# Moving the quantising of feed-forward weights into the steps of a cross attention

### What is the reference?

```python
def fp4_quant_dequant(x):                      # blocks of 16 along the last dim
    scale = jnp.maximum(jnp.max(jnp.abs(xb), -1, keepdims=True) / 6.0, 1e-12)
    idx = jnp.searchsorted(_MID, jnp.abs(xb / scale))
    return (_GRID[idx] * jnp.sign(xb) * scale).reshape(shape)
x = x + gated_toeplitz(_layernorm(x))          # first stage
# cross attention, 16 heads of 8: 256 queries on 1601 keys per row
q, k = layernorm(q), layernorm(k)
out = softmax(q * SCALE @ k.T) @ v
x = x + out @ Wp + bp
# feed-forward with quantised inputs and weights (352 x 128)
gate, y = fp4_linear(x, w_gate), fp4_linear(x, w_up)
x = x + fp4_linear(silu(gate) * y, w_down)
```

### Which lines change?

The first stage no longer quantises the gate and up weights on either engine. VectorE does these steps at steps 14 to 17 of the attention, behind the step's pairs; GpSimd does its share ahead of its other work of step 17. VectorE's down steps, ahead of all steps before, go to steps 27 to 31; GpSimd's share, at step 14 before, goes to step 37. Their work and its waits are as before.

```diff
@@ stage_first
-        QUANT = {8: (0,), 9: (1, 2), 10: (3,), 12: (5,)}
...
-                for n in range(QSTEPS):
-                    weights.quantise_up_pool(pool, quantizer, n)
...
-                    for step in QUANT.get(m, ()):
-                        weights.quantise_up(dve, quantizer, step)
@@ constants of the cross attention
-DOWN_AT = KT + 1
+UP_STEPS = {14: (0,), 15: (1, 2), 16: (3,), 17: (5,)}
+UP_AT = 17
+DOWN_STEPS = {27: (0,), 28: (1, 2), 29: (3,), 30: (4,), 31: (5,)}
+DOWN_AT = 37
@@ stage_cross, VectorE
-                for k in range(QSTEPS):
-                    late.weights.quantise_down(dve, late.quantizer, k)
...
+                    for k in UP_STEPS.get(step, ()):
+                        late.weights.quantise_up(dve, late.quantizer, k)
+                    for k in DOWN_STEPS.get(step, ()):
+                        late.weights.quantise_down(dve, late.quantizer, k)
@@ stage_cross, GpSimd
                 for step in range(first, last):
+                    if step == UP_AT:
+                        for k in range(QSTEPS):
+                            late.weights.quantise_up_pool(pool, late.quantizer, k)
                     if step == DOWN_AT:
                         for k in range(QSTEPS):
                             late.weights.quantise_down_pool(pool, late.quantizer, k)
```

### What does the profiler show before the change?

The page is one execution under the profiler, slowest core; times in us unless marked ns, Lnnn a source line. Parts: engine busy times, 40 slices in busy tenths (PEclk is TensorE's granted clock), DMA queues, the critical chain, the costliest instruction groups (busy, mean ns, idle before and its releaser), DMA issues. The chain is left out here.

```text
span 332.4 us, 9044 instructions; the slowest of 8 cores (328.0 to 332.4 us)
## 1 busy us (share of the span) xinstructions
PE 285.9 (86%) x3003; PEld 137.4 (41%) x3003; DVE 219.5 (66%) x449; ACT 213.8 (64%) x363; POOL 85.2 (26%) x157
## 2 busy tenths in 40 slices
PE   7748887879969999999989899988998887989874
PEld 2315766544633343333334333323535343554343
DVE  0266665359988889887867997799323889237332
ACT  1253954366448878878886787877886365643744
POOL 5005817415660103010002252235000114004100
PEclk9996999799999999999999999999999997999999
DMA  6999232222032222000000000000000000000001
GB/s 148 296 279 306 99 103 93 107 100 102 0 102 79 108 103 106 8 3 0 2 2 2 5 0 2 2 2 1 3 2 2 0 3 1 2 0 4 2 1 32
DMA packets 6812, 18.39 MB, mean 55 GB/s; under 512 B 928, under 2 KB 3056, under 8 KB 6768
## 3 DMA queue, kind: packets, MB, share of 16 engines
q1 hardware_dynamic: 6272, 17.65, 16.1%
q10 hardware_dynamic: 496, 0.16, 0.2%
HBM read 15.91 MB, written 1.90 MB: 54 GB/s over the span
## 5 line engine op out<-in xcount | busy, mean ns | idle before, releaser
L1244 DVE TENSOR_REDUCE mpart<-slot 128x2 f32<-128x802 f32 x128 | 122.1, 989 | 18.5 <-PE slot L1011 16.6
L1193 ACT ACTIVATE pT<-slot 128x1024 f32<-128x1024 f32 (+1 forms) x78 | 78.1, 1023 | 14.4 <-PE slot L1023 13.6
L1011 PE MATMUL slot<-Kst,Qu 64*128 64x401 f16 x256 | 43.5, 336 | 8.2 <-ACT pT L1193 4.5
L1040 PE MATMUL acc<-pT,v 128*9 128x256 f32 (+1 forms) x624 | 47.9, 381 | 0.0
L1023 PE MATMUL slot<-Qs,Kst 64*128 64x256 bf16 (+1 forms) x416 | 40.9, 273 | 2.7 <-DVE mpart L1244 1.4
L1011 PEld LDWEIGHTS slot<-Kst,Qu 64*128 64x128 bf16 x256 | 13.9, 93 | 39.6 <-issue 37.6
L1193 ACT ACTIVATE kU<-slot 128x1024 f32<-128x1024 f32 (+1 forms) x26 | 26.6, 1024 | 3.4 <-PE slot L1023 2.9
L1023 PEld LDWEIGHTS slot<-Qs,Kst 64*128 64x128 f16 (+1 forms) x416 | 14.6, 95 | 29.3 <-issue 26.5
L1919 DVE TENSOR_REDUCE c_nmax<-lring 128x2 f32<-128x256 f32 (+1 forms) x32 | 15.8, 546 | 5.1 <-PE lring L1594 5.0
L1799 ACT ACTIVATE Kst<-lring 128x256 f32<-128x256 f32 (+1 forms) x32 | 13.8, 490 | 5.5 <-PE lring L1594 5.5
L168 POOL TENSOR_TENSOR kn<-kU,krs 128x512 f32<-128x512 f32 (+1 forms) x8 | 8.3, 1032 | 34.3 <-DVE tscale L500 22.0
(11 more groups left out here) (377 smaller groups left out, 493.8 us busy)
## 6 DMA issues: line engine op xcount, KB each, us to landing
Kst<-kscr SPq DMA_DIRECT2D x32, 200.1 KB
xnat<-in_x_rows_dram SPq DMA_DIRECT2D x4, 512.0 KB, 12.7
xcols<-in_x_cols_dram SPq DMA_DIRECT2D x4, 512.0 KB, 18.2
ctxT<-in_ctx_cols_dram SPq DMA_DIRECT2D x2, 800.5 KB, 10.6
kscr<-khl SPq DMA_DIRECT2D x4, 400.2 KB
wt<-in_weights_dram SPq DMA_DIRECT2D x1, 576.0 KB, 18.0
cm<-in_const_mats_dram SPq DMA_DIRECT2D x1, 512.0 KB, 17.8
wp<-in_wp_dram SPq DMA_DIRECT2D x2, 256.0 KB, 6.4
```

Of the source, the lines that this page charges most:

```text
L1011: ins = mm(slot("PAIR", n)[:, o, 0:UCOL], Qu[b][64 * o:64 * o + 64, 2 * q + i, P * half:P * half + P], keys.Kst[b][64 * o:64 * o + 64, 2 * ...
L1040: ins = mm(acc[32 * i:32 * i + HD + 1, 0:L], keys.v9[b][0:r, kt, 4 * q + i, :], pT[s % PBUF][0:r, i % 2, L * (i // 2):L * (i // 2) + L], s ...
L1193: activation(pT[s % PBUF][0:r, :, :], slot("SCORES", s)[0:r, :, :], ACT.Exp).then_inc(exp_done, 1)
L1244: v.tensor_reduce(mpart[gr % 2][:, half, 2 * i:2 * i + 2, c], slot("PAIR", n)[:, :, 0:UCOL], AX.X, ALU.max)\
```

### How long did it take before?

| | before |
|---|---|
| median of 3 runs | 331.81 us (330.45 to 332.25) |
| profiled execution | 334.7 us, span 332.4 us |
| TensorE busy | 285.9 us (86%) |
| VectorE busy | 219.5 us (66%) |
| ScalarE busy | 213.8 us (64%) |
| GpSimd busy | 85.2 us (26%) |
| first stage | to about 64 us |
| cross attention, granted clock of 80 to 260 us | 1.00 |

### What did the forecast say?

TensorE was taken to set the pace in the cross attention's steady part, with GpSimd's short split holding all up. Terms: +4.2 + 0.5 + 0.5 - 0.5 = +4.7, less 0.5 won back: 331.8 + 4.2 = 336.0 us, range 332.0 to 338.5.

### Faster or slower?

The edit cost 3.0% of the run time.

The changed kernel takes 342.35 us (340.98 to 344.89, 4 runs) against 331.77 us before (330.45 to 332.25, 4 runs): a ratio of 1.030, 95% interval 1.025 to 1.035, so 8 to 12 us slower. The forecast was 336.0 us with 338.5 us as its upper end. Some executions of every kernel run some per cent slower with a lower granted clock on the cores of a die, and the times in this document leave them out.

What follows compares the result with a forecast made beforehand.

Steps and rivals of the forecast that it cites:

- The wait: Third group's split in the cross attention: GpSimd's 4.5 us down-weight share delays it, so TensorE stands about 4.2 us at the transposes.
- Little slack later to win it back: After the third group's transposes: TensorE has little slack to recover the lost time; 0.5 us was booked as won back.
- VectorE's overflow: Attention steps 14 to 17 (2.6 us) and 27 to 31 (2.4 us): work exceeds VectorE's slack by about 0.5 us each.
- The 0.5 us credited to the shorter first stage: First stage: VectorE loses 2.6 us of work, mostly sitting in waits for TensorE, so only -0.5 us was credited.
- Removing the down steps at the start of the attention: VectorE's down steps (65.26 to 67.6) ended before a 0.83 us wait for ScalarE, so removing them brings 0.
- The forecast's case for a faster kernel: First stage gives up to 1.5 us and deeper slots win back the stall: 330.5 us; chance of faster 0.10.
- The rival: Follow-up theory, not in the prediction: VectorE work in the attention and core 3's lower clock near 94 to 100 us cause most loss.

### Why was the prediction right about the wait and wrong in its size?

The forecast was 336.0 us (332.0 to 338.5), slower than before; 342.35 us was measured. The main cause of the measured outcome: GpSimd's part of quantising the down weights, 4.5 us of work, was put ahead of the short split of the third group's maxima in GpSimd's fixed order. TensorE, which works in its own fixed order too, stood 4.26 us before the transposes that need the split, on every one of the eight cores, and its clock was then at the lower level for 4.0 to 6.4 us. Together this made one interval of 18.1 us into 24.1 to 25.0 us. With that part moved two steps later, behind the split, and all else of the change kept, the kernel was back at 1.003 of the time before (0.997 to 1.009). With that part alone moved to step 37 in the kernel before, the interval grew to 23.7 to 24.8 us and the mean span of the cores by 6.9 us; the time, 343.68 us in only three runs, was 9.2 us higher, but with an interval of the ratio (0.988 to 1.052) that would not show it alone.

- **The wait, forecast at about 4.2 us from the 4.5 us of work less 0.3 us of slack: right.** It was 4.26 us on core 3, and 4.26 to 4.28 us on the others. The order of the work gave it to 0.1 us, since the copy before it, the share and the split ran back to back.
- **"Little slack later to win it back", with 0.5 us booked as won back: the booking was wrong.** From the fourth reduction to the end it took 185.9 us before and 186.0 after, in the mean of the cores. Nothing came back.
- **The step that failed: the wait was priced as standing time alone.** The sum had no term for the clock. Behind the wait the granted clock was 0.50 for 4.0 to 6.4 us, and that cost 1.8 to 2.7 us more. With products that nobody reads put into the wait, the clock stayed at 1.00, the interval fell to 22.4 us, the wait and nothing else, and the kernel took 339.78 us, 1.017 of the time before (1.011 to 1.023) against 1.030 without them. This is the largest term that was missed.
- **VectorE's overflow, forecast at 0.5 us for each of the two insertions: near.** It was 0.6 us for the up steps (18.17 to 18.78 us between two reductions, both at full clock) and 0.3 us for the down steps (19.48 to 19.80). The first was not paid in the mean of the eight cores, 19.5 us in both kernels, since fewer of them had a low clock there after the change; why fewer had is not known.
- **The 0.5 us credited to the shorter first stage: not found where it was expected.** One Silu did start 0.45 us earlier, but from a fixed point before it to the next Silu it took 9.24 us in both kernels, since VectorE only waited longer for TensorE. The attention did start 1.0 us earlier in the mean of the cores, but with two cores at a low clock near 50 to 60 us instead of four; with the share behind the split, which has the same short first stage, the mean start was 61.3 us against 61.0 us before, so a gain is not shown. Removing the down steps at the start of the attention was forecast at 0 and was 0.00.

The forecast's case for a faster kernel needed up to 1.5 us from the first stage and the wait won back. The wait was not won back, and the first is not shown.

With the sizes as measured the sum is 331.8 + 4.3 + 2.2 + 0.9 = 339.2 us. The time is that of the slowest core, and the slowest lay 3.8 us over the mean of the eight in the changed kernel against 2.6 us in the kernel before. That is 1.2 us more, 340.4 us. Why the cores lie further apart is not shown. The fall of the clock by different amounts is not enough: with the wait filled, where the interval was equal on all cores to 0.02 us, the slowest still lay 3.6 us over the mean. The mean core span bears out the sum in the main: 336.9 us over the four runs, and 335.9 us in the profiled one, against 330.1 us in the profiled execution before. The last 2 us up to 342.35 are not settled: the interval of the measurement reaches down to a ratio of 1.025, or 340.1 us, so they may be no more than its scatter. The profiled executions before and after, 334.7 and 341.74 us, are 7.0 us apart, close to the 7.4 us of the three terms.

The rival, that the VectorE work in the attention makes the loss, was wrong by its size: with all of that work left in and only GpSimd's part moved, 0.9 us of mean span was left. Nor does the lower clock of core 3 near 94 to 100 us explain the loss, though it looks so in a comparison of that core alone. Before, six of the eight cores had a clock under 0.9 between 90 and 100 us, and after only three; core 3 merely was among the other ones each time.

### What carries over to other kernels?

When work is moved on an engine with little to do, its busy share says nothing: look for the next short instruction in that engine's order that another engine waits for, and how much slack it has. Here 4.5 us of work cost nothing that could be measured two steps later and 6 to 7 us where it stood. Price a stop of TensorE as the wait plus the slower products behind it, and compare all cores by intervals between fixed events before a difference on one core is believed.

### What did the runs show of the hardware that was not expected?

A single stop of TensorE of 4.3 us, in a stretch that otherwise ran at a granted clock of 1.00, was followed on every core by a stretch of 4.0 to 6.4 us at the lower level, and the part of the loss that came on top varied from 1.8 to 2.7 us from core to core while the wait itself varied by 0.02 us. Products without use in the wait removed it entirely. The wait could be reckoned to 0.1 us from the timeline; the clock's share could not.
